# Expert outputs added to the token rows in DRAM by accumulating indirect DMAs, in a graph, attention and expert layer

## The chip, the cores and the metric

One core of a Trainium2 chip runs the kernel. The metric is the device time of one execution in microseconds (us). Before the change it is 5018.44 us, the median of 3 runs (5017.83 to 5028.82).

## The reference

6250 tokens (nodes) of 256 features pass through a graph convolution of three layers and a linear attention, and then through a mixture of 8 experts, of which the change touches the last step alone:

```python
logits = xt @ Wr + br                      # xt: the layer-normed tokens, [6250, 256]
top_p, top_idx = jax.lax.top_k(jax.nn.softmax(logits), 2)
weights = top_p / top_p.sum(axis=-1, keepdims=True)
xe = xn[None] * ln_g[:, None] + ln_b[:, None]
h = gelu(einsum('end,edh->enh', xe, W1) + b1[:, None])
y = einsum('enh,ehd->end', h, W2) + b2[:, None]
out = (weights[:, :, None] * take_along_axis(transpose(y, (1, 0, 2)), top_idx[:, :, None], 1)).sum(1)
x = x + out
```

Each token goes to two of the 8 experts, and the two results, weighted by its gates, are added to its row. All of it is float32.

## The kernel before, in words

The tokens are 49 tiles of 128 rows (NT = 49, the last one of 106 rows), held in SBUF in `nodes`. The graph and attention stages take most of the time and are the same in both kernels. The expert stage sorts the tokens' copies by expert into blocks of 256 rows (BT). An expert's rows fill whole blocks; with these inputs there are 53 blocks in all. The block numbers at which experts begin are in `blk_no`, so the loops over blocks have bounds read at run time on every engine.

The stage goes like this:

- **Slots.** VectorE computes for each token its two gates and its two slots, that is, row numbers in the DRAM tensor `routed_in`. It signals `slots_ready` (L1413). Rows of no token go to dump rows behind the slots.
- **Scatter** (L1417 `spread` on VectorE, L508 `scatter` on GpSimd). For each tile VectorE copies the two slot columns to `sidx` and writes the normalized rows to a staging tile `st`, of which there are two. GpSimd issues two indirect DMAs per tile (L512), which write the 128 rows of 1024 bytes to their slots. VectorE may write a staging tile again only when both DMAs from it have landed (L1418). GpSimd loads the weights of experts 0 and 1 and the rows of `b2` ahead of the scatter. `routed_in` is filled with zeros at the start of the kernel (L335).
- **Blocks.** SP loads the 256 rows of a block to `xs` (L382) when TensorE has turned the block before. TensorE turns the rows (L846, `turn_rows`, in the middle of the block before), VectorE scales them by the expert's layer norm (L1434, `rows_in`), TensorE multiplies them with W1 (L831, `up`), ScalarE applies GELU (L1016), TensorE multiplies with W2 (L838, `down`), VectorE adds b2 (L1442, `rows_out`) and SP stores the 256 rows to `routed_out` (L386). SP issues the store of a block ahead of the load of the block after the next.
- **Weights** (L501, L502). Two sets lie in SBUF. GpSimd loads the next set, two DMAs of 1024 KB, when TensorE has finished the last block of the expert that used it.
- **Fetch and combine** (L527 `fetch` on GpSimd, L1464 `ask` and L1454 `combine` on VectorE). When all blocks are stored, GpSimd gathers for each tile the rows of both experts from `routed_out` by two indirect DMAs (L531), VectorE multiplies them by their gates and adds them to the tile of `nodes` (L1459, L1461), and SP stores the tile to the output (L394). Two tiles are in flight.

All DMAs of GpSimd are in one queue and all those of SP in another, each issued in the order of the program.

Of the kernel before, what the change touches and what calls it, by code (L numbers as in the profile page):

```python
# [7 lines left out]
ALU = mybir.AluOpType  # L8
# [28 lines left out]
def gps_layer(nc, x, src, dst, gnn_W, gnn_b, Wqkv, ln1_g, ln1_b, mix_W1, mix_b1, mix_W2, mix_b2,  # L37
# [39 lines left out]
    LEAST = -(-2 * N // BT)  # L77
    NE = NT * NX


    adj = nc.dram_tensor("adj", (NT, P, NT * P), F16, kind="Internal").ap()
    routed_in = nc.dram_tensor("routed_in", (SLOTS + 2 * P, D), F32, kind="Internal").ap()
    routed_out = nc.dram_tensor("routed_out", (SLOTS, D), F32, kind="Internal").ap()

    with ExitStack() as ctx:
# [129 lines left out]
        take1 = sb("take1", [P, NT], I32)  # L215
        take2 = sb("take2", [P, NT], I32)
# [10 lines left out]
        xs = abuf[:, 0:2 * D].rearrange("p (a n) -> p a n", a=2)  # L227
# [3 lines left out]
        hs, hT, st = (abuf[:, 3584 + i * 2 * D:3584 + (i + 1) * 2 * D].rearrange("p (s n) -> p s n", s=RING) for i in range(3))  # L231
# [21 lines left out]
        dve_past = sem("dve_past"); pe_past = sem("pe_past"); pool_past = sem("pool_past")  # L253
# [36 lines left out]
        f_idx = sem("f_idx"); f_got = [sem(f"f_got{s}") for s in range(RING)]; f_vo = sem("f_vo")  # L290
        f_ready = sem("f_ready"); f_out = [sem(f"f_out{s}") for s in range(RING)]
# [14 lines left out]
        def _(sp):  # L306
            sp.sem_inc(b_out, 16)
            for s in range(RING):
                sp.sem_inc(f_out[s], 16)
                sp.sem_inc(a_out[s], 16)  # L310
# [23 lines left out]
            zr = zeros[:, 0:D].unsqueeze(1).broadcast_to([P, NBLK * BT // P + 2, D])  # L334
            sp.dma_start(routed_in.rearrange("(a p) d -> p a d", p=P), zr).then_inc(zero_out, 16)  # L335
# [37 lines left out]

            sp.wait_ge(slots_ready, 1)
            sp.wait_ge(zero_out, 32)
# [16 lines left out]
            def store(t, s, rows_=P):  # L392
                sp.wait_ge(f_ready, t + 2)
                sp.dma_start(out[bass.ds(t * P, rows_), :], st[0:rows_, s, :]).then_inc(f_out[s], 16)  # L394
            with sp.Fori(0, NT // 2) as i:
                store(2 * i, 0)
                store(2 * i + 1, 1)
            store(NT - 1, 0, LAST)
            for s in range(RING):
                sp.wait_ge(f_out[s], 16 * (USES[s] + 1))  # L400
# [3 lines left out]
        def _(pool):  # L404
# [10 lines left out]
            pool.memset(halves[:, :], -0.5)  # L415
            c.link(pool.iota(dump[:, :], [[0, NT]], base=SLOTS, channel_multiplier=1, allow_small_or_imprecise_dtypes=True))
# [78 lines left out]
            pool.wait_ge(zero_out, 32)  # L495
# [12 lines left out]
            def scatter(t, s, before_):  # L508
                pool.wait_ge(r_xs, t + 1)
                pool.sem_inc(pool_past, 1)  # L510
                for k in range(2):
                    pool.indirect_dma_start(  # L512
                        out=routed_in, out_offset=bass.IndirectOffsetOnAxis(ap=sidx[:, s, k:k + 1].bitcast(U32), axis=0),
                        in_=st[:, s, :], in_offset=None).then_inc(scat[s], 16)
# [3 lines left out]
            with pool.Fori(1, NX // 2) as i:  # L518
                weights(2 * i, 0)
                weights(2 * i + 1, 1)  # L520


            total = pool.value_load(blk_no[0:1, NX:NX + 1], min_val=NX, max_val=NBLK)
            pool.wait_ge(b_out, total * 16 + 16)
            pool.sem_inc(pool_past, 1)

            def fetch(t, s, before_):  # L527
                pool.wait_ge(f_idx, t + 1)
                pool.sem_inc(pool_past, 1)
                for k, to in ((0, hs), (1, hT)):  # L530
                    pool.indirect_dma_start(  # L531
                        out=to[:, s, :], out_offset=None, in_=routed_out,
                        in_offset=bass.IndirectOffsetOnAxis(ap=sidx[:, s, k:k + 1].bitcast(U32), axis=0)
                    ).then_inc(f_got[s], 16)
            by_two(pool, fetch)
# [485 lines left out]
        def _(dve):  # L1021
# [10 lines left out]
            dve.sem_inc(f_ready, 1)  # L1032
            dve.memset(dst_i, NO_NODE).then_inc(raw_clear, 1)
            dve.memset(src_i, -1).then_inc(raw_clear, 1)
            dve.memset(zeros[:, :], 0.0)
            dve.memset(ones16[:, :], 1.0)
# [465 lines left out]
```

## Time and profile before

| | |
|---|---|
| median of 3 runs | 5018.44 us |
| the profiled execution, its own time | 5026.15 us |
| its span in the trace | 5024.5 us |
| TensorE busy | 4160.3 us, 83% |
| VectorE busy | 2498.8 us, 50% |
| GpSimd busy | 480.2 us, 10% |
| DMA, mean over the span | 85 GB/s |

Engines are named PE (TensorE matmul), PEld (TensorE weight load), DVE (VectorE), ACT (ScalarE), POOL (GpSimd) and SP. A timeline row gives the start in us, the length in us, the engine, the line of the kernel, the operation, what is written and read, and a count; in brackets stands the idle time of the engine ahead of it and what ended that. Landing of a DMA is counted from its issue.

### The profile page before, as it was taken

The numbers are of one execution on the slowest core, as the hardware profiler recorded it, in microseconds if no ns is written. First come the engines' busy times: TensorE is split into PE (matmuls) and PEld (weight loads), VectorE is DVE, ScalarE is ACT, GpSimd is POOL, SyncE is SP. The second block draws the span as 40 slices with busy tenths as digits, with TensorE's granted clock in tenths as the row PEclk, the third lists the DMA queues.
The fourth block names the chain that finished last, engine by engine and source line by source line (L and its number), as shares of the span: only waits on it lengthen the run. The fifth ranks groups of instructions, "written<-read, shape, count | busy, mean of one in ns | idle before, by whom it ended". The sixth has DMA issues, their size and how long they took to land. (4 is left out here: it accounts for less than half of the span.)

```text
span 5024.5 us, 91346 instructions
## 1 busy us (share of the span) xinstructions
PE 4160.3 (83%) x27769; PEld 3098.4 (62%) x27770; DVE 2498.8 (50%) x8110; ACT 1098.8 (22%) x2360; POOL 480.2 (10%) x631
## 2 busy tenths in 40 slices
PE   4968888888887779999899995999998079999960
PEld 3923333333333438888688884999997068888850
DVE  7999988888888772111311112555556211111113
ACT  1001222222223340000200002333332023333320
POOL 1000000000000000000000000232323610000015
PEclk7589888888888879999899997999999589999985
DMA  7000011111111123343233332333332312111123
GB/s 212 0 0 26 38 51 51 51 51 51 51 58 58 77 90 128 129 141 133 100 141 135 134 141 87 110 120 115 117 118 71 121 48 69 52 50 50 54 60 116
DMA packets 141416, 427.50 MB, mean 85 GB/s; under 512 B 25829, under 2 KB 85180, under 8 KB 134986
## 3 DMA queue, kind: packets, MB, share of 16 engines
q1 hardware_dynamic: 124346, 376.39, 21.0%
q0 software_dynamic: 16256, 49.93, 3.0%
q10 hardware_dynamic: 784, 0.79, 0.1%
q8 instruction: 18, 0.29, 0.0%
q14 instruction: 12, 0.10, 0.0%
HBM read 298.46 MB, written 128.59 MB: 85 GB/s over the span
## 5 line engine op out<-in xcount | busy, mean ns | idle before, releaser
L758 PE MATMUL bank<-xbuf,abuf 128*128 128x256 f16 (+1 forms) x7203 | 1620.9, 274 | 19.8 <-DMA abuf<-adj 11.3
L760 PE MATMUL bank<-xbuf,abuf 128*128 128x256 f16 x7203 | 1615.9, 273 | 0.1
L1181 DVE TENSOR_SCALAR xbuf<-xbuf 128x392 f16<-128x392 f16 x3264 | 1086.6, 374 | 0.0
L718 PE MATMUL bank<-xbuf 128*128 128x392 f16 x3264 | 971.0, 393 | 110.6 <-DVE xbuf L1181 101.5
L758 PEld LDWEIGHTS bank<-xbuf,abuf 128*128 128x128 f16 x7203 | 700.6, 97 | 144.1 <-issue 19.4
L718 PEld LDWEIGHTS bank<-xbuf 128*128 128x128 f16 x3264 | 329.8, 106 | 705.5 <-DVE xbuf L1181 620.7
L760 PEld LDWEIGHTS bank<-xbuf,abuf 128*128 128x128 f16 x7203 | 699.7, 97 | 104.4 <-issue 1.0
L1178 DVE TENSOR_TENSOR xbuf<-xbuf 128x256 f16<-128x256 f16 x1632 | 461.5, 283 | 204.9 <-issue 123.2
L925 ACT ACTIVATE abuf<-bank 128x392 f16<-128x392 f32 x784 | 326.3, 503 | 1043.9 <-PE bank L722 1043.9
L831 PE MATMUL bank<-abuf,xbuf 128*128 x1696 | 432.9, 383 | 11.3 <-issue 9.9
L838 PE MATMUL bank<-xbuf,abuf 128*128 128x256 f32 x1696 | 436.5, 385 | 0.0
L1147 DVE TENSOR_REDUCE ymax<-prod (+1 forms) x147 | 61.0, 415 | 638.8 <-ACT prod L900 638.8
L831 PEld LDWEIGHTS bank<-abuf,xbuf 128*128 128x128 f32 x1696 | 320.7, 192 | 56.5 <-issue 14.6
L838 PEld LDWEIGHTS bank<-xbuf,abuf 128*128 128x128 f32 x1696 | 316.0, 191 | 60.6 <-ACT abuf L1016 21.0
L1016 ACT ACTIVATE abuf<-bank,fb1col 128x256 f32<-128x256 f32 x424 | 200.7, 473 | 659.6 <-PE bank L831 659.6
L430 POOL TENSOR_TENSOR col<-col,halves 128x1 f32<-128x1 f32 x49 | 26.9, 549 | 2149.2 <-DVE col L1278 2149.2
L1434 DVE TENSOR_SCALAR abuf<-bank,fgcol,fbcol 128x256 f32 (+1 forms) x108 | 53.7, 539 | 351.9 <-PE bank L846 351.9
L1442 DVE TENSOR_TENSOR abuf<-bank,xbuf 128x256 f32<-128x256 f32 x106 | 40.0, 419 | 364.9 <-PE bank L838 364.9
L597 PE MATMUL bank<-abuf 128*128 128x49 f16 x1664 | 168.5, 278 | 47.0 <-DVE abuf L1128 47.0
L896 ACT ACTIVATE hrowT<-bank 128x256 f32<-128x256 f32 x147 | 57.6, 392 | 671.1 <-PE bank L609 671.0
L597 PEld LDWEIGHTS bank<-abuf 128*128 128x128 f16 x1664 | 162.0, 150 | 53.4 <-DVE abuf L1128 52.2
L712 PE MATMUL bank<-zeros 128*128 128x2 f16 x784 | 92.8, 173 | 121.3 <-ACT abuf L925 112.3
(261 smaller groups left out, 3428.6 us busy)
## 6 DMA issues: line engine op xcount, KB each, us to landing
abuf<-adj SPq DMA_DIRECT2D x147, 800.0 KB, 5.9
abuf<-adj SPq DMA_DIRECT2D x147, 768.0 KB, 4.5
adj<-abuf SPq DMA_DIRECT2D x49, 1568.0 KB, 5.2
xbuf<-in_L_ffn_W_dram POOLq DMA_DIRECT2D x16, 1024.0 KB, 7.4
routed_in<-zeros SPq DMA_DIRECT2D x1, 14592.0 KB, 44.6
abuf<-routed_in SPq DMA_DIRECT2D x54, 256.0 KB, 2.7
routed_out<-abuf SPq DMA_DIRECT2D x53, 256.0 KB, 2.2
nodes<-in_x_dram SPq DMA_DIRECT2D x1, 6144.0 KB
```

The source lines that it names most:

```text
L597: mm_ = pe.matmul(psO[:, 0:NT], od_lo[s][:, :, k], od_hi[s][:, :, k], start=False, stop=False)
L712: pe.matmul(windows[b][:, HB:HB + 2], zb[:, 0:P], zb[:, 0:2], start=True, stop=False)
L718: mm_ = pe.matmul(windows[u * PW + b][:, 0:HB], onehot_lo[:, u, :, k], onehot_w[:, u, k, b * HB:(b + 1) * HB], start=False, stop=False)
L758: return pe.matmul(acc[s][:, 0:wide_], a16[:, s, h, :], x_hi[:, h, 0:wide_], start=(h == 0), stop=(h == NT - 1))
L760: return pe.matmul(acc[s][:, 0:D], a16[:, s, h, :], x_lo[:, h, :], start=False, stop=False)
L831: mm_ = pe.matmul(ups[m % 4][:, 0:BT], w_up[s][:, c_, m * P:(m + 1) * P], xeT[:, bass.ds(b % 2, 1), c_, :], start=(c_ == 0), stop=(c_ == H ...
L838: mm_ = pe.matmul(psY[a][:, 0:D], hidT[:, m, a * P:(a + 1) * P], w_dn[s][:, m, :], start=(m == 0), stop=(m == MH - 1))
L925: act.activation(a16[:, s, :, d0:d0 + 8], windows[b][:, 0:HB].rearrange("p (d n) -> p n d", n=NT), ACT.Copy, scale=0.25).then_inc(win_free ...
L1016: act.activation(hidT[:, m, :], bank[4 + m % 4][:, 0:BT], ACT.Gelu, bias=fb1col[:, bass.ds(e, 1), m:m + 1]).then_inc(b_h, 1)
L1147: dve.tensor_reduce(ymax[:, 0, bass.ds(t, 1)], prod[:, bass.ds(t, 1), :], AX_X, ALU.max)
L1178: dve.tensor_tensor(onehot_lo[:, u, :, :], iota_lo2, sl_pair[:, bass.ds(q_, 1), :].broadcast_to([P, P, CK]), ALU.is_equal)
L1181: dve.tensor_scalar(onehot_w[:, u, k, :], iota_w, w_base[:, bass.ds(t * WPT + g * WB + u, 1)], key[:, bass.ds(q_ + k, 1)], ALU.add, ALU.is ...
```

## The change

The table of rows in DRAM gets two more columns (DR = 258): the number of the token and its gate for this expert. They are scattered with the row and come back with the block. Dump and unused slots name rows behind the last token. A new DRAM tensor `sums` begins with the tokens' rows. For each block VectorE multiplies the result by the gates, and GpSimd adds the two halves of 128 rows to the rows of `sums` by accumulating indirect DMAs, each waited for before the next is issued. The weights of an expert two ahead are loaded by GpSimd behind the adds of the expert that used that set. When all blocks are added, SP copies `sums` to the output by one DMA. `routed_out`, the fetch, the combine and the stores by tile go.

```diff
+    routed = nc.dram_tensor("routed", (SLOTS + 2 * P, DR), F32, kind="Internal").ap()
+    sums = nc.dram_tensor("sums", (N + P, D), F32, kind="Internal").ap()
...
-            zr = zeros[:, 0:D].unsqueeze(1).broadcast_to([P, (NBLK - LEAST) * BT // P, D])
-            sp.dma_start(routed_out[LEAST * BT:SLOTS, :].rearrange("(a p) d -> p a d", p=P), zr).then_inc(zero_out, 16)
+            sp.wait_ge(c_tags, 1)
+            zr = blank[:, :].unsqueeze(1).broadcast_to([P, NBLK * BT // P + 2, DR])
+            sp.dma_start(routed.rearrange("(a p) d -> p a d", p=P), zr).then_inc(zero_out, 16)
+            sp.dma_start(sums[N:N + P, :], zeros[:, 0:D]).then_inc(sums_in, 16)
...
+            sp.wait_ge(n_out, NT + 1)
+            sp.dma_start(sums[0:(NT - 1) * P, :].rearrange("(t p) d -> p t d", p=P), nodes[:, 0:NT - 1, :]).then_inc(sums_in, 16)
+            sp.dma_start(sums[(NT - 1) * P:N, :], nodes[0:LAST, NT - 1, :]).then_inc(sums_in, 16)
             sp.wait_ge(slots_ready, 1)
...
             def load_rows(b):
                 sp.wait_ge(b_T, b + 1)
-                sp.dma_start(xs, routed_in[bass.ds(b * BT, BT), :].rearrange("(a p) d -> p a d", p=P)).then_inc(xs_in, 16)
-            def store_rows(b):
-                sp.wait_ge(b_yc, b + 2)
-                sp.dma_start(routed_out[bass.ds(b * BT, BT), :].rearrange("(a p) d -> p a d", p=P), ys).then_inc(b_out, 16)
+                sp.wait_ge(b_tag, b + 1)
+                sp.dma_start(xs, routed[bass.ds(b * BT, BT), :].rearrange("(a p) d -> p a d", p=P)).then_inc(xs_in, 16)
             load_rows(0)
             with sp.Fori(0, last) as b:
                 load_rows(b + 1)
-                store_rows(b)
...
+            sp.wait_ge(b_added, last + 1)
+            sp.sem_inc(sp_past, 1)
+            sp.dma_start(out, sums[0:N, :]).then_inc(all_out, 16)
+            sp.wait_ge(all_out, 16)
...
             def weights(e, s):
-                if not (isinstance(e, int) and e < RING):
-                    pool.wait_ge(b_y, pool.value_load(blk_no[0:1, bass.ds(e - 1, 1)], min_val=0, max_val=NBLK) + 1)
...
+            pool.wait_ge(sums_in, 48)
+            def add_rows(e):
+                lo = pool.value_load(blk_no[0:1, bass.ds(e, 1)], min_val=0, max_val=NBLK)
+                hi = pool.value_load(blk_no[0:1, bass.ds(e + 1, 1)], min_val=0, max_val=NBLK)
+                with pool.Fori(lo, hi) as b:
+                    pool.wait_ge(b_ys, b + 1)
+                    for a in range(2):
+                        pool.sem_inc(pool_past, 1)
+                        pool.indirect_dma_start(
+                            out=sums, out_offset=bass.IndirectOffsetOnAxis(ap=tag[:, 1, a, 0:1].bitcast(U32), axis=0),
+                            in_=ys[:, a, :], in_offset=None, compute_op=ALU.add).then_inc(b_out, 16)
+                        pool.wait_ge(b_out, b * 32 + 16 * (a + 1))
+                    pool.sem_inc(b_added, 1)
+            with pool.Fori(0, NX // 2 - 1) as i:
+                add_rows(2 * i)
+                weights(2 * i + 2, 0)
+                add_rows(2 * i + 1)
+                weights(2 * i + 3, 1)
+            add_rows(NX - 2)
+            add_rows(NX - 1)
...
             def spread(t, s, before_):
                 dve.wait_ge(scat[s], 32 * before_)
                 copy(sidx[:, s, 0:1], slot1[:, bass.ds(t, 1)])
                 copy(sidx[:, s, 1:2], slot2[:, bass.ds(t, 1)])
-                dve.tensor_scalar(st[:, s, :].unsqueeze(1), nodes[:, bass.ds(t, 1), :], mv[:, bass.ds(t, 1), 0:1], rstd[:, bass.ds(t, 1)],
-                                  ALU.subtract, ALU.mult).then_inc(r_xs, 1)
+                dve.tensor_copy(st[:, s, :, D:D + 1].bitcast(I32), token[:, bass.ds(t, 1)].unsqueeze(1).broadcast_to([P, 2, 1]))
+                copy(st[:, s, 0, D + 1:DR], gate1[:, bass.ds(t, 1)])
+                copy(st[:, s, 1, D + 1:DR], gate2[:, bass.ds(t, 1)])
+                dve.tensor_scalar(st[:, s, :, 0:D], nodes[:, bass.ds(t, 1), :].broadcast_to([P, 2, D]), mv[:, bass.ds(t, 1), 0:1],
+                                  rstd[:, bass.ds(t, 1)], ALU.subtract, ALU.mult).then_inc(r_xs, 1)
...
                                       ALU.mult, ALU.add).then_inc(b_xT, 1)
+                dve.tensor_copy(tag[:, 0, :, :], xs[:, :, D:DR]).then_inc(b_tag, 1)
             def rows_out(b, e):
                 dve.wait_ge(b_y, b + 2)
-                dve.wait_ge(b_out, b * 16 + 16)
                 for a in range(2):
                     ins = dve.tensor_tensor(ys[:, a, :], bank[2 + a][:, 0:D], b2rows[:, bass.ds(e * D, D)], ALU.add)
                 ins.then_inc(b_yc, 1)
+                dve.wait_ge(b_yc, b + 2)
+                for a in range(2):
+                    ins = dve.tensor_scalar(ys[:, a, :], ys[:, a, :], tag[:, 1, a, 1:2], None, ALU.mult)
+                ins.then_inc(b_ys, 1)
+            def move_tags(b):
+                dve.wait_ge(b_added, b + 1)
+                dve.wait_ge(b_tag, b + 2)
+                dve.tensor_copy(tag[:, 1, :, :], tag[:, 0, :, :]).then_inc(tag_moved, 1)
+                dve.wait_ge(tag_moved, b + 1)
...
                 with dve.Fori(lo, hi) as b:
+                    move_tags(b)
                     rows_in(b + 1, dve.value_load(blk_e[0:1, bass.ds(b + 1, 1)], min_val=0, max_val=NX))
                     rows_out(b, e)
```

In the diff the empty lines between functions are left out. Two casts of VectorE (L1409, `take1` and `take2`) go as well.

## Rows read from the trace of the kernel before

**Rows 1.** The page of the profile: busy time by engine.

```profile
PE 4160.3 (83%) x27769; PEld 3098.4 (62%) x27770; DVE 2498.8 (50%) x8110; ACT 1098.8 (22%) x2360; POOL 480.2 (10%) x631
```

**Rows 2.** Three stretches: us, then busy time by engine (instructions), granted clock, DMA share, GB/s.

```profile
3905.80:4049.50 143.70, 0.00 (x0) 0.00 (x0) 31.56 (x141) 0.00 (x0) 94.13 (x98) 0.50 0.33 121
4049.50:4853.77 804.27, 775.14 (x3608) 662.16 (x3608) 92.99 (x212) 277.97 (x528) 9.72 (x12) 0.99 0.16 50
4853.77:5024.50 170.73, 0.00 (x0) 0.00 (x0) 56.11 (x198) 0.00 (x0) 92.97 (x98) 0.51 0.38 114
```

**Rows 3.** Timeline of the scatter, and VectorE's wait in the list of waits.

```profile
3980.32 0.95 POOL L512 DMA_INDIRECT routed_in<-abuf,sidx  x1 [0.65 <-issue]
3981.58 0.96 POOL L512 DMA_INDIRECT routed_in<-abuf,sidx  x1 [0.30 <-issue]
...
3984.12 0.26 DVE L1025 TENSOR_SCALAR sidx<-slot 128x1 int32 x2 [2.11 <-DMA routed_in<-abuf,sidx]
3984.49 0.41 DVE L1421 TENSOR_SCALAR abuf<-nodes,mv,rstd 128x256 f32 x1
3985.72 0.95 POOL L512 DMA_INDIRECT routed_in<-abuf,sidx  x1 [0.65 <-issue]
...
DVE sidx L1025 <- DMA routed_in<-abuf,sidx: 105.0, 46, 16.4
```

**Rows 4.** Timeline of one block between two expert ends.

```profile
4179.08 0.76 DVE L1442 TENSOR_TENSOR abuf<-bank,xbuf 128x256 f32<-128x256 f32 x2 [6.78 <-PE bank L838]
...
4184.76 0.60 PE L846 MATMUL bank<-ident,abuf 128*128 128x128 f32 x4
...
4193.03 1.89 PE L831 MATMUL bank<-abuf,xbuf 128*128 x8
4193.47 0.76 DVE L1442 TENSOR_TENSOR abuf<-bank,xbuf 128x256 f32<-128x256 f32 x2 [6.78 <-PE bank L838]
```

**Rows 5.** The end of an expert: timeline, row load, the block behind, and all such waits.

```profile
4143.59 0.76 DVE L1442 TENSOR_TENSOR abuf<-bank,xbuf 128x256 f32<-128x256 f32 x2 [6.78 <-PE bank L838]
4144.04 0.76 POOL L501 DMA_DIRECT2D xbuf<-in_L_ffn_W_dram  x1 [96.90 <-PE bank L838]
...
4145.45 0.37 SPq L382 DMA_DIRECT2D abuf<-routed_in  x1
...
4154.26 0.86 PE L846 MATMUL bank<-ident,abuf 128*128 128x128 f32 x4 [3.39 <-DMA abuf<-routed_in]
...
4164.69 0.76 DVE L1442 TENSOR_TENSOR abuf<-bank,xbuf 128x256 f32<-128x256 f32 x2 [8.24 <-PE bank L838]
...
abuf<-routed_in SPq DMA_DIRECT2D x1, 256.0 KB, 8.7
...
4155.60:4170.00 14.40, 14.40 (x62) 12.12 (x62) 1.61 (x4) 4.99 (x10) 0.00 (x0) 0.92 0.13 36
...
PE bank L846 <- DMA abuf<-routed_in: 14.9, 5, 3.4
```

**Rows 6.** DMA issues of the whole span: name, engine, operation, count, KB each, us to landing.

```profile
abuf<-routed_in SPq DMA_DIRECT2D x54, 256.0 KB, 2.7
routed_in<-abuf,sidx POOLq DMA_INDIRECT x98, 2.4
abuf<-routed_out,sidx POOLq DMA_INDIRECT x98, 2.8
```

**Rows 7.** The middle of the fill, the last store's rate (5019 to 5024.5 us) and issues.

```profile
56.00:94.00 38.00, 6.42 (x64) 6.19 (x64) 33.36 (x104) 0.00 (x0) 8.22 (x1) 0.50 1.04 347
...
GB/s 0 0 0 0 0 0 0 0 22 22 37 37 45 45 37 37 22 45 45 15 30 37 45 45 60 45 45 45 30 0 0 0 0 0 0 0 0 0 0 0
L394 SPq DMA_DIRECT2D out_dram<-abuf x49: 317/332/367, 4863.7 to 5019.4; - x49
```

**Rows 8.** Last token row, and DMA from 3871 to 3901 us.

```profile
L1233 DVE TENSOR_TENSOR nodes<-tmp,prod x49: 424/425/427, 3166.1 to 3870.7; 128x256 f32 x48, 128x256 f32<-128x256 f32 x1
...
DMA packets 1, 0.01 MB, mean 0 GB/s; under 512 B 0, under 2 KB 0, under 8 KB 0
```

More of the change, by code:

```diff
@@ L214, in gps_layer @@
         slot2 = sb("slot2", [P, NT], I32)
-        take1 = sb("take1", [P, NT], I32)
-        take2 = sb("take2", [P, NT], I32)
+        token = sb("token", [P, NT], I32)
+        blank = sb("blank", [P, DR])
+        tag = sb("tag", [P, 2, 2, 2])
         valid = sb("valid", [P, NT])
@@ L226, in gps_layer @@
         cnt8i = sb("cnt8i", [P, 16], I32)
-        xs = abuf[:, 0:2 * D].rearrange("p (a n) -> p a n", a=2)
+        xs = abuf[:, 0:2 * DR].rearrange("p (a n) -> p a n", a=2)
         xeT = abuf[:, 5120:5120 + 4 * D].rearrange("p (s a n) -> p s a n", s=RING, a=2)
@@ L230, in gps_layer @@
         hidT = abuf[:, 6 * D:6 * D + MH * BT].rearrange("p (m n) -> p m n", m=MH)
-        hs, hT, st = (abuf[:, 3584 + i * 2 * D:3584 + (i + 1) * 2 * D].rearrange("p (s n) -> p s n", s=RING) for i in range(3))
+        st = abuf[:, 3584:3584 + 2 * RING * DR].rearrange("p (s k n) -> p s k n", s=RING, k=2)
         bank = [ctx.enter_context(nc.psum_tensor(f"bank{i}", [P, 512], F32)) for i in range(8)]
@@ L252, in gps_layer @@
         vo = sem("vo"); po = sem("po")
-        dve_past = sem("dve_past"); pe_past = sem("pe_past"); pool_past = sem("pool_past")
+        dve_past = sem("dve_past"); pe_past = sem("pe_past"); pool_past = sem("pool_past"); sp_past = sem("sp_past")
         act_past = sem("act_past")
@@ L289, in gps_layer @@
         b_y = sem("b_y"); b_yc = sem("b_yc"); b_out = sem("b_out")
-        f_idx = sem("f_idx"); f_got = [sem(f"f_got{s}") for s in range(RING)]; f_vo = sem("f_vo")
-        f_ready = sem("f_ready"); f_out = [sem(f"f_out{s}") for s in range(RING)]
+        b_tag = sem("b_tag"); b_added = sem("b_added"); c_tags = sem("c_tags"); tag_moved = sem("tag_moved"); b_ys = sem("b_ys"); sums_in = sem("sums_in"); all_out = sem("all_out"); f_vo = sem("f_vo")
         block = ctx.enter_context(nc.Block())
@@ L389, in _ @@
                 load_rows(b + 1)
-                store_rows(b)
[L392 to L400, printed above, removed]
+            sp.wait_ge(b_added, last + 1)
+            sp.sem_inc(sp_past, 1)
+            sp.dma_start(out, sums[0:N, :]).then_inc(all_out, 16)
+            sp.wait_ge(all_out, 16)
         @block.gpsimd
@@ L415, in _ @@
             pool.memset(halves[:, :], -0.5)
+            pool.iota(token[:, :], [[P, NT]], base=0, channel_multiplier=1)
+            pool.iota(blank[:, D:D + 1].bitcast(I32), [[0, 1]], base=N, channel_multiplier=1).then_inc(c_tags, 1)
             c.link(pool.iota(dump[:, :], [[0, NT]], base=SLOTS, channel_multiplier=1, allow_small_or_imprecise_dtypes=True))
@@ L494, in _ @@
             pool.wait_ge(slots_ready, 1)
[L495 removed]
+            pool.wait_ge(zero_out, 16)
             def weights(e, s):
[L499 to L500 removed]
                 pool.dma_start(w_up[s], ffn_W1[bass.ds(e, 1), :, :].rearrange("e (c p) n -> p (e c) n", p=P)).then_inc(wx_in[s], 16)
@@ L512, in scatter @@
                     pool.indirect_dma_start(
-                        out=routed_in, out_offset=bass.IndirectOffsetOnAxis(ap=sidx[:, s, k:k + 1].bitcast(U32), axis=0),
-                        in_=st[:, s, :], in_offset=None).then_inc(scat[s], 16)
+                        out=routed, out_offset=bass.IndirectOffsetOnAxis(ap=sidx[:, s, k:k + 1].bitcast(U32), axis=0),
+                        in_=st[:, s, k, :], in_offset=None).then_inc(scat[s], 16)
             by_two(pool, scatter)
[L518 to L535, printed above, removed]
+            pool.wait_ge(sums_in, 48)
[18 more added lines that the diff above has]
+            add_rows(NX - 1)
         @block.tensor
@@ L1031, in _ @@
             dve.sem_inc(b_yc, 1)
-            dve.sem_inc(f_ready, 1)
+            dve.sem_inc(b_added, 1)
+            dve.sem_inc(b_tag, 1)
             dve.memset(dst_i, NO_NODE).then_inc(raw_clear, 1)
@@ L1035, in _ @@
             dve.memset(zeros[:, :], 0.0)
+            dve.memset(blank[:, 0:D], 0.0)
+            dve.memset(blank[:, D + 1:DR], 0.0)
             dve.memset(ones16[:, :], 1.0)
@@ L1405, in _ @@
             c.link(dve.tensor_scalar(inv, valid[:, :], -float(P), float(P), ALU.mult, ALU.add))
-            for oh, f, slot, take in ((oh1, f1, slot1, take1), (oh2, f2, slot2, take2)):
+            for oh, f, slot in ((oh1, f1, slot1), (oh2, f2, slot2)):
                 c.link(dve.tensor_tensor(s_a, oh, start_r, ALU.mult))
                 c.link(dve.tensor_reduce(f, te(s_a), AX_X, ALU.add))
-                c.link(dve.tensor_copy(take[:, :], f))
                 if oh is oh2:
@@ L1450, in _ @@
                 with dve.Fori(lo, hi) as b:
+                    move_tags(b)
                     rows_in(b + 1, dve.value_load(blk_e[0:1, bass.ds(b + 1, 1)], min_val=0, max_val=NX))
                     rows_out(b, e)
-            def combine(t, s, before_):
-                dve.wait_ge(f_got[s], 32 * (before_ + 1))
-                dve.wait_ge(f_out[s], 16 * (before_ + 1))
-                k = Chain(dve, f_vo, t)
-                dve.wait_ge(f_ready, t + 1)
-                k.link(dve.scalar_tensor_tensor(out=tmp[:, :], in0=hs[:, s, :], scalar=gate1[:, bass.ds(t, 1)],
-                                                in1=nodes[:, bass.ds(t, 1), :], op0=ALU.mult, op1=ALU.add))
-                dve.scalar_tensor_tensor(out=st[:, s, :], in0=hT[:, s, :], scalar=gate2[:, bass.ds(t, 1)],
-                                         in1=tmp[:, :], op0=ALU.mult, op1=ALU.add).then_inc(f_ready, 1)
-            def ask(t, s, before_):
-                copy(sidx[:, s, 0:1], take1[:, bass.ds(t, 1)])
-                copy(sidx[:, s, 1:2], take2[:, bass.ds(t, 1)]).then_inc(f_idx, 1)
-            ask(0, 0, 0)
-            with dve.Fori(0, NT // 2) as i:
-                ask(2 * i + 1, 1, i)
-                combine(2 * i, 0, i)
-                ask(2 * i + 2, 0, i)
-                combine(2 * i + 1, 1, i)
-            combine(NT - 1, 0, NT // 2)
 _GNN = ("L0_gnn_W", "L0_gnn_b")
```

10 lines of the change are left out of this document (2 added, 8 removed).

## The prediction

> **What bounds the kernel now.** I read the page's busy shares first [rows 1]: TensorE is busy 83% of the span, but that is an average over stages. So I cut the end of the span, the only part that the change touches, into three stretches [rows 2]. In the first, 143.70 us, rows are scattered to the expert blocks and TensorE does nothing. In the second, 804.27 us, the expert blocks run and TensorE is busy 775.14 us: this stretch is TensorE's. In the third, 170.73 us, the finished rows are fetched and combined, and TensorE is idle again. The reader should see that only the second stretch has cover under which work can hide; in the first and the third every added or removed step of the chain counts.
>
> Then the timelines. In the scatter [rows 3] two tiles take 5.40 us (3980.32 to 3985.72). GpSimd works for nearly all of it, yet each pair of issues starts 0.82 us after VectorE's staging write ended, and VectorE itself waited for the landing of the rows two tiles back (105.0 us of waits in all). It is one loop: issue 1.26, landing 2.54 after the second issue began, staging 0.78, hand-over 0.82, together 5.40.
>
> In the blocks [rows 4] one block takes 14.38 us (4179.08 to 4193.47 at VectorE's bias add), and VectorE waited 6.78 us ahead of its bias add, so it has room. At the end of an expert [rows 5] the next weights and the next block's rows are asked for within 1.4 us of each other; the rows land so late that TensorE stands 3.39 us for them, runs slower for a while at a granted clock of 0.92 of full speed behind it, and the block takes 21.10 us (4143.59 to 4164.69). Five such waits are in the trace, 14.9 us of pure waiting. The excess of a block is 6.72 us, five times 33.6. 53 blocks of 14.38 are 762 of the 804 us, so this is most of the other 42; the rest is the first load and the first block.
>
> **The tail.** Removed: 98 gathers, 98 combining VectorE instructions, 98 index copies and 49 stores, with the wait for the last block store: from the last bias add (4853.77) to the end, 170.73 us [rows 2]. In its place, from the same bias add: two adds 0.76, the self-wait about 0.12 and two gate multiplies, 0.80 (nearest, the staging write of one tile at 0.41 each; bounds 0.5 to 1.0), hand-over to GpSimd 0.81, two accumulating DMAs one after the other, then one copy of 6.4 MB.
>
> Call L the time from the start of an accumulating issue to its landing. No row shows one. A plain scatter lands 2.4 us and a gather 2.8 us after issue [rows 6]. An add has to fetch its destination and then write it, so the two bounds are 2.4, all of it overlapped, and 5.2, the one after the other. I take the middle, 3.8, as reads of the two operands should overlap and the write can't. Behind each landing GpSimd needs another 0.81 to issue again, or 0.30 to release the next engine.
>
> The copy from DRAM to DRAM isn't in the trace either. The fill of the routed rows, from 128 partitions, moved 347 GB/s in its middle; the 106 rows of the last store moved about 45 GB/s where they ran best [rows 7]. 106 is 2 times 53 and 45 is near 2/16 of 347, so the row count seems to set how many of 16 engines work. 6250 rows divide by 10: an estimate of 10/16 of 347, 217 GB/s, is 29.5 us. At 347 it would be 18.4 us, at 45 it would be 142 us; I take 29.5, as the last store is the nearest shape with a count not divisible by 16. Issue, receipt and the end add 2.7 us (the last store took 5.1 us from issue to the end, 2.4 of it data at 45 GB/s).
> The Trainium skill ("DMA: Bandwidth & Descriptors", on why a DMA increments its semaphore by 16) says that the engines used are the largest number up to 16 that divides the slowest dimension of both sides; by that, the copy runs on 10 engines, and by its figure for large transfers on all 16, 425 GB/s, it would be 15 us. By that rule the trace agrees for 106 rows: 2 engines' worth.
>
> Tail after: 0.76+0.12+0.80+0.81+3.8+0.81+3.8+0.30+29.5+2.7 = 43.4. Gain 127.3.
>
> **The scatter.** Staging grows by three small VectorE instructions (token and two gates; 0.13 each, as the index copies go) and the normalizing write covers 512 values instead of 256: 0.41 grows to 0.69 if 0.13 of it is fixed, bounds 0.41 and 0.82. Since the loop above is closed by VectorE, this is paid: 0.39+0.28 = 0.67 per round of two tiles, 24 rounds, +16 us. Bounds +9 and +29, the upper one with a landing 0.4 us later, like the gather's, for rows of 1032 bytes. Nothing hides it. Two casts of slots go: -0.4.
>
> **The blocks.** The store of 256 KB per block goes from SP's queue. Added on VectorE: two multiplies and two small tag copies, under 1.3 us of a 14.4 us block in which VectorE works 1.75, 92.99 over 53 [rows 2]; added on GpSimd: 106 accumulating DMAs, 2 per block. Their cost depends on one loop. The tags of a block may be moved only when the adds of the block before are done, and VectorE prepares the next block's input only behind that move. From a bias add this is 0.76+0.12+0.80+0.81+L+0.81+L+0.30+0.25 (tag move and self-wait)+0.50 (first input half) = 4.35+2L, with L 3.8 that is 11.95. TensorE needs the input 13.95 us after the bias add (4179.08 to 4193.03). Slack 2.0 us, so no loss. The adds of block b gate block b+2's start, the preparing of which is bounded over two blocks: each us of L above 4.8 costs one us per block, not two. Late next: the load of the rows behind, which now waits for the tag copy, at about 12.7; it is needed at 20.1 (14.38 and the 5.68 from 4179.08 to 4184.76) and takes 2.7 [rows 4, 6]. Slack 4.7.
>
> At an expert's end the weights are moved behind that expert's last adds on GpSimd's queue, to 11.2 us; two issues, 1.7 us. The row load at 12.7 meets them as now and takes 8.7 us [rows 5]: 21.4. Needed, with the expert switch of 1.2, at 21.3. So the wait of 3.39 and the slow clock behind it shrink to near nothing: -28 of the 33.6 (bounds: nothing gained, all gained). The next adds come behind the weights in the same queue, at most 1.6 us later, inside the slack. New weights are then 1.5 experts or more away from use.
>
> **Costed at nothing:** the store of the token rows to DRAM (6.3 MB, 18 us at 347 GB/s), under the 30 us from the last token row (3870.7) to the slots, in which hardly a DMA runs [rows 8]; without that cover 18 us. SP then only waits for the slots. The start-up fill has rows 8 bytes longer; its first reader is the scatter at 3905.8 [rows 2].
>
> **Sum:** -127.3 +16 -0.4 -28 = -139.7 us. The sum is against the profiled run, 5026.15 us (span 5024.5), which stands 7.7 above the median of 5018.44. On the median: 4878.7.
>
> **The rivals.** (a) *The adds land between 4.8 and 6.8 us.* Then they close the loop over two blocks, and the load collides at the expert ends as now. At 5.2, the upper bound: 53 x 0.4 = 21, 28 not won, tail +2.8: 4931. For it: the destination's read is serial by nature. Against: data per add is 128 KB. Chance 0.17.
> (b) *The row additions are not overlapped within an engine.* Place: the wait of GpSimd on each accumulating DMA. 128 rows over 16 engines are 8 each; if each pays its own round trip, 2.8-0.95 = 1.85 us, L is 0.95+8x1.85 = 15.8, each block 11 us longer, 583 us, and 28 not won: about 5513. This mechanism decides from L = 6.8 on, where 53 x (L-4.8) and the tail have eaten the gain: at 8 us it would be about 5084. Against it: scatters pipeline their 128 rows. Slower, chance 0.08.
> (c) *The final copy falls on one engine*, being one contiguous run: 6.4 MB at 347/16 = 21.7 GB/s is 295 us, total 5144; at the last store's 45 GB/s it would be 4991. Slower, chance 0.04.
> (d) *The collision stays although the adds are fast*, or the scatter goes to its upper bound: 4892 to 4920. Chance 0.15.
> (e) *The copy runs at 347 GB/s* and adds land in 2.4: 4865. Chance 0.16.
>
> **How the numbers follow.** The likeliest case, all as summed, has 0.38 and its own range 4862 to 4895. With (a), (d) and (e), all faster, 0.86 is there; 0.02 more lies within 0.3% (15 us, about what a measurement of this kernel can tell from no change), where (a) and (b) meet. Slower 0.12, from (b) and (c). The range goes from 4850 (e, with all 33.6 won and the scatter at its lower bound, 4852) to 4965 (a, at 5.8): it leaves out (b) and (c).
>
> **What would show it.** Right: a last stretch of about 43 us from the last bias add; accumulating DMAs landing in 3 to 4.5 us; blocks still 14.38 us, TensorE without waits for VectorE's input; scatter rounds of 6.07 us; copy near 217 GB/s. Wrong: TensorE's up-projections waiting for VectorE at every block (rival a or b), 16 or 1 engines in the copy, blocks of 21 us at expert ends, or a scatter loop that GpSimd closes instead.

## The result, and the profile after

The changed kernel takes 4972.23 us (median of 4 runs, 4965.93 to 4977.19) against 5023.23 us (4 runs, 5017.83 to 5028.82) for the kernel before beside it: a ratio of 0.9898, with a 95% interval of 0.9879 to 0.9917. It is faster by about 51 us. The prediction was 4879 us, a gain of 140 from the 5018.44 known then; 4972 lies above its range of 4850 to 4965.

The profiled run took 4977.19 us, with a span of 4975.6. First two lines of its page, the second from the list of DMA queues (packets, MB, share). Then three stretches, cut and laid out as in [rows 2]:

```profile
span 4975.6 us, 91283 instructions
q14 instruction: 128, 1.05, 0.1%
```

```profile
4000.95:4161.06 160.11, 0.00 (x0) 0.00 (x0) 53.24 (x282) 0.00 (x0) 95.36 (x98) 0.50 0.30 108
4161.06:4942.69 781.63, 767.43 (x3608) 657.79 (x3608) 138.69 (x423) 278.38 (x528) 172.81 (x116) 0.99 0.27 52
4942.69:4975.60 32.91, 0.00 (x0) 0.00 (x0) 1.37 (x4) 0.00 (x0) 3.10 (x2) 0.53 0.66 202
```

The last stretch is 32.91 us where it was 170.73. But the first begins at 4000.95, where it began at 3905.80: the kernel had already lost 95 us before anything that the prediction had looked at. Between four marks (GpSimd's first request for weights once the slots are known, the first bias add, the last bias add, the end) the whole difference can be laid out, in us of the profiled runs:

| from | to | before | after | difference | forecast |
|---|---|---|---|---|---|
| start | slots | 3901.62 | 3996.49 | +94.9 | 0 |
| slots | first bias add | 170.01 | 186.26 | +16.3 | +16 |
| first | last bias add | 782.14 | 759.94 | -22.2 | -28 |
| last bias add | end | 170.73 | 32.91 | -137.8 | -127 |
| start | end | 5024.5 | 4975.6 | -48.9 | -140 |

So the three stages of the change gave 143.7 us, close to the forecast, and 94.9 went in a stage whose code nobody touched. It is the building of the adjacency tiles, from about 290 to 1860 us in the kernel before, a loop of VectorE with TensorE behind it. The lists of waits from 500 to 1900 us (us in total, times, longest) show it, of before:

```profile
DVE xbuf L1178 <- issue: 120.6, 106, 3.7
```

and after, where that line is L1175:

```profile
DVE xbuf L1175 <- issue: 194.4, 117, 5.6
```

"issue" is time in which VectorE waited for no engine and no DMA that the profile shows, and it grew from 120.6 to 194.4 us, with the longest gap going from 3.7 to 5.6 us, while VectorE's instructions in these 1400 us fell from 4372 to 4176. This window cuts the loop off, which ends later after than before. The page has it for the whole loop (last number: us of "issue"), before and after:

```profile
L1178 DVE TENSOR_TENSOR xbuf<-xbuf 128x256 f16<-128x256 f16 x1632 | 461.5, 283 | 204.9 <-issue 123.2
L1175 DVE TENSOR_TENSOR xbuf<-xbuf 128x256 f16<-128x256 f16 x1632 | 483.1, 296 | 292.8 <-issue 214.6
```

That is 91.4 us more of "issue", nearly all of the 94.9 that were lost. The timeline of the kernel after, VectorE alone, has such a gap where one turn of the outer loop ends and the next begins, 5.01 us; in the middle of the loop, gaps of 4.2 to 5.6 us follow each other every 65 us or so, once in each turn:

```profile
857.65 0.42 DVE L1144 TENSOR_REDUCE ymax<-prod  x1
857.98 0.42 DVE L1145 TENSOR_REDUCE ymax<-prod  x1
863.41 0.29 DVE L1175 TENSOR_TENSOR xbuf<-xbuf 128x256 f16<-128x256 f16 x1 [5.01 <-issue]
863.62 0.85 DVE L1178 TENSOR_SCALAR xbuf<-xbuf 128x392 f16<-128x392 f16 x2
```

And a queue of fetched instructions has grown. In the page's list of DMA queues (packets, MB, share) of the kernel before it is

```profile
q14 instruction: 12, 0.10, 0.0%
```

and after 128 packets, 1.05 MB. 113 of the fetches lie between 500 and 1990 us, about five in each turn of VectorE's outer loop; in the kernel before there are 3. One of the fetches after falls inside the gap shown, between 860 and 862 us. The page's other queue of instructions, q8, has 18 packets in both. The chain that ended last has "issue" at 4% in both pages, so that view alone does not show it.

The rest of the profile after is as foreseen in kind. The timeline of one block of the kernel after (L1441 is the bias add, L1445 the multiply, L518 the accumulating DMA, L1451 the move of the tags, L1433 the input scaling), answering to [rows 4]:

```profile
4182.75 0.76 DVE L1441 TENSOR_TENSOR abuf<-bank,xbuf 128x256 f32<-128x256 f32 x2 [6.57 <-PE bank L832]
4183.54 0.62 DVE L1445 TENSOR_SCALAR abuf<-abuf,tag 128x256 f32<-128x256 f32 x2
4184.97 1.61 POOL L518 DMA_INDIRECT sums<-abuf,tag  x1 [26.41 <-DVE abuf L1445]
4189.64 1.58 POOL L518 DMA_INDIRECT sums<-abuf,tag  x1 [3.06 <-DMA sums<-abuf,tag]
...
4193.58 0.17 DVE L1451 COPY tag<-tag 128x4 f32<-128x4 f32 x1 [9.43 <-POOLq L522]
4194.91 0.99 DVE L1433 TENSOR_SCALAR abuf<-bank,fgcol,fbcol 128x256 f32 x2 [1.16 <-issue]
...
4196.87 1.89 PE L825 MATMUL bank<-abuf,xbuf 128*128 x8
4197.19 0.76 DVE L1441 TENSOR_TENSOR abuf<-bank,xbuf 128x256 f32<-128x256 f32 x2 [1.21 <-PE bank L832]
```

Its timeline from the last bias add on, L390 being the copy to the output:

```profile
4942.69 0.75 DVE L1441 TENSOR_TENSOR abuf<-bank,xbuf 128x256 f32<-128x256 f32 x2 [1.31 <-PE bank L832]
4943.48 0.62 DVE L1445 TENSOR_SCALAR abuf<-abuf,tag 128x256 f32<-128x256 f32 x2
4945.07 1.55 POOL L518 DMA_INDIRECT sums<-abuf,tag  x1 [8.39 <-DVE abuf L1445]
4949.56 1.55 POOL L518 DMA_INDIRECT sums<-abuf,tag  x1 [2.94 <-DMA sums<-abuf,tag]
4953.24 0.63 SPq L390 DMA_DIRECT2D out_dram<-sums  x1
```

And its DMA issues, with the median us to landing last, as in [rows 6]:

```profile
routed<-abuf,sidx POOLq DMA_INDIRECT x98, 2.5
sums<-abuf,tag POOLq DMA_INDIRECT x106, 3.8
out_dram<-sums SPq DMA_DIRECT2D x1, 6250.0 KB, 22.0
```

An accumulating DMA is issued in 1.55 us and lands 3.8 us after the issue began, where the scatter has 2.4 [rows 6]. The tag is moved 10.83 us behind the bias add, the input of the next block begins at 12.16 and TensorE needs its first half at 14.12, so 1.4 us were to spare (the first half of the input takes 0.5). This block takes 14.44 us, nearly all others between expert ends 14.38 or 14.39 as before. The copy to the output landed in 22.0 us.

### The profile page after: what moved, and what is told of

Same layout as the page of the kernel before. It is cut to its first block and busy times, and to the rows that moved or that the text cites. A ratio compares the mean times of both kernels' runs of the same rounds, so it can differ in the third digit from the quotient of the medians.

```text
span 4975.6 us, 91283 instructions
## 1 busy us (share of the span) xinstructions
PE 4174.5 (84%) x27769; PEld 3092.0 (62%) x27770; DVE 2517.9 (51%) x8274; ACT 1099.3 (22%) x2360; POOL 554.3 (11%) x641
## 3 DMA queue, kind: packets, MB, share of 16 engines
q14 instruction: 128, 1.05, 0.1%
## 5 line engine op out<-in xcount | busy, mean ns | idle before, releaser
L712 PE MATMUL bank<-xbuf 128*128 128x392 f16 x3264 | 993.0, 401 | 192.0 <-DVE xbuf L1178 185.5
L1178 DVE TENSOR_SCALAR xbuf<-xbuf 128x392 f16<-128x392 f16 x3264 | 1109.8, 387 | 3.3 <-issue 1.0
L1175 DVE TENSOR_TENSOR xbuf<-xbuf 128x256 f16<-128x256 f16 x1632 | 483.1, 296 | 292.8 <-issue 214.6
L1451 DVE COPY tag<-tag 128x4 f32<-128x4 f32 x53 | 9.0, 171 | 487.4 <-POOLq L522 486.4
L518 POOL DMA_INDIRECT sums<-abuf,tag x106 | 165.5, 1561 | 596.7 <-DVE abuf L1445 418.4
L706 PE MATMUL bank<-zeros 128*128 128x2 f16 x784 | 94.1, 173 | 121.7 <-ACT abuf L919 113.3
```

The costliest lines, as they stand in the source:

```text
L518: pool.indirect_dma_start(out=sums, out_offset=bass.IndirectOffsetOnAxis(ap=tag[:, 1, a, 0:1].bitcast(U32), axis=0), in_=ys[:, a, :], in_o ...
L706: pe.matmul(windows[b][:, HB:HB + 2], zb[:, 0:P], zb[:, 0:2], start=True, stop=False)
L712: mm_ = pe.matmul(windows[u * PW + b][:, 0:HB], onehot_lo[:, u, :, k], onehot_w[:, u, k, b * HB:(b + 1) * HB], start=False, stop=False)
L1175: dve.tensor_tensor(onehot_lo[:, u, :, :], iota_lo2, sl_pair[:, bass.ds(q_, 1), :].broadcast_to([P, P, CK]), ALU.is_equal)
L1178: dve.tensor_scalar(onehot_w[:, u, k, :], iota_w, w_base[:, bass.ds(t * WPT + g * WB + u, 1)], key[:, bass.ds(q_ + k, 1)], ALU.add, ALU.is ...
```

## Experiments: where the 95 us went

In all of these the build loop itself stays as it is; what changes is how many of VectorE's instructions stand ahead of it. The listing of the built program, not printed here, has the loop of 276 instructions at place 183 of VectorE's program before and 186 after: the change adds two clears and a net of one semaphore start ahead of it.

**The loop put back,** to place 182: two clears go to GpSimd, and two semaphore starts of VectorE to a place behind the loop.

```diff
-            dve.sem_inc(b_added, 1)
-            dve.sem_inc(b_tag, 1)
...
-            dve.memset(blank[:, 0:D], 0.0)
-            dve.memset(blank[:, D + 1:DR], 0.0)
...
+            pool.memset(blank[:, 0:D], 0.0)
+            pool.memset(blank[:, D + 1:DR], 0.0)
             pool.iota(token[:, :], [[P, NT]], base=0, channel_multiplier=1)
...
+            dve.sem_inc(b_added, 1)
+            dve.sem_inc(b_tag, 1)
             dve.wait_ge(b2_in, 16)
```

> The changed kernel, with VectorE's two clears of the blank row given to GpSimd and its two semaphore starts moved behind the slots, so that VectorE's adjacency-build loop stands one instruction earlier than in the kernel before instead of three later. Theory A (the place of that loop in VectorE's program decides whether instructions are fetched anew in each turn; in the changed kernel 116 more fetches of 8 KB stand in the trace than before, nearly all between 500 and 1970 us): the last token row comes back from 3966 to about 3871 us, the fetches fall from 128 to about 12, and the time falls by 90 to 97 us, to about 4878. Theory B (the build is slower because of something else that the change brings: other tile addresses, the longer zero fill, another chip state): the last token row stays near 3966 us and the time near 4972.

4877.55 us (4876.02 to 4882.73) against 5023.94: ratio 0.9709, interval 0.9693 to 0.9726. The last token row's instruction now starts at 3866.2 us (3966.0 in the changed kernel, 3870.7 in the kernel before [rows 8]), and by the page the added fetches are gone:

```profile
span 4875.4 us, 91283 instructions
q14 instruction: 13, 0.11, 0.0%
```

In the expert stage only the two semaphore starts were moved in, and it takes as long as before them. The build stage gave back all of the 95 us.

**The kernel before, made slow by three idle instructions.**

```diff
             dve.sem_inc(c_vec, 1)
+            for _ in range(3):
+                dve.sem_inc(dve_past, 1)
```

> The kernel before, with three idle semaphore increments on VectorE at its start and nothing else. Theory A: the build loop stands where it does in the changed kernel, so the time rises by 90 to 97 us, to about 5115, with about 128 instruction fetches, and the last token row comes near 3966 us. Theory B: nothing changes, 5018 to 5025 us.

5115.38 us (5110.68 to 5116.61), ratio 1.0179 (1.0162 to 1.0196): 91 us lost with nothing else changed. So tile addresses and the longer fill aren't needed for it, nor is GpSimd's program, which the run before had changed too. The page's line of the instruction queue:

```profile
q14 instruction: 127, 1.04, 0.1%
```

**Thirty instead of three, before and after.** The same lines with `range(30)`.

> The kernel before with thirty idle semaphore increments instead of three. If what counts is which boundary of a fetched block the loop of 276 instructions lies across, moving it by another 27 takes it to a place where it needs no third block again: about 5020 us and some 12 fetches. If what counts is only the number of instructions ahead of the loop, it is as slow as with three, or slower: 5115 or more. Theory B: 5018 to 5025 as well, so it is told apart from A only together with the run with three.

> The changed kernel with thirty idle semaphore increments on VectorE at its start. Theory A with block boundaries: fast again in the build, about 4878 us, though it has more instructions than the changed kernel. Theory A without boundaries, or theory B: 4972 us or more.

5036.47 us (ratio 1.0024, 1.0015 to 1.0034) and 4890.14 us (ratio 0.9733, 0.9717 to 0.9749), with 13 and 14 fetches. More instructions ahead of the loop, and it is fast again: it is the place that counts, not the number. Both are some 12 us slower than the kernel that they are to be compared with (5023.94 and 4877.55 us). In the profiled run of the second some 7 of them come in the build loop, with "issue" unchanged there (122.4 us against 121.7); what makes them stays open.

**How wide the bad stretch is.** The same lines on the kernel before, with 1, 2, 16 and 25, and then 6, 9 and 12 increments, one run each, on other chips. The kernel before took 5023.64 us beside the first four and 5027.27 us beside the last three.

> The kernel before with one idle semaphore increment on VectorE at its start. The build loop becomes slow somewhere between none and three more. Slow shows as about 127 instruction fetches and 5115 us, fast as about 12 and 5024. I have no ground to say which of one, two or three it is.

> The same with two. Slow if the run with one is slow; otherwise open.

> The same with sixteen. If the loop of 276 instructions is slow only where it lies across two boundaries of fetched blocks, with blocks of B instructions it is slow at 276 - B - 1 or fewer neighbouring places out of B. Two fetches of 8 KB follow each other in the trace, and with 64 bytes per instruction that is B = 256 and 19 places: from one to three more up to nineteen to twenty-one more. So sixteen more is slow: 5115 us, about 127 fetches. If only three more or so is a bad place, it is fast.

> The same with twenty-five. By the same count of 19 places it is behind the bad stretch: about 5030 us, about 12 fetches. If the stretch is wider than 19 places (smaller room for fetched code), it is slow. The Trainium skill (Runtime: NRT & Kernel Launch, Instruction fetch mechanics) gives blocks of 256 instructions and room for two; by that it is fast.

> The kernel before with six idle semaphore increments on VectorE at its start. Two and three more are slow, sixteen more is fast, so the bad stretch is 2 to 14 places wide, not 19. If it is a boundary effect of a loop somewhat shorter in fetched code than in the listing, the stretch is one unbroken piece: six slow (5115 to 5120 us, about 127 fetches) unless it ends before. If badness is a matter of single places, six can be anything and the three runs need not be ordered.

> The same with nine. By one unbroken stretch: slow only if six is slow.

> The same with twelve. By one unbroken stretch: slow only if six and nine are slow; fast if the stretch is under 11 places.

| more ahead | 0 | 1 | 2 | 3 | 6 | 9 | 12 | 16 | 25 | 30 |
|---|---|---|---|---|---|---|---|---|---|---|
| us | 5024 | 5022.65 | 5120.24 | 5115.38 | 5100.03 | 5103.41 | 5151.85 | 5026.82 | 5023.52 | 5036.47 |
| fetches | 12 | 12 | 127 | 127 | 129 | 128 | 128 | 13 | 13 | 13 |

All five places tried from two to twelve more are slow, and both below two and all from sixteen on are fast. If the places between are alike, it is one stretch of 11 to 14 places, and at its near edge a single instruction decides; the far edge lies between twelve and sixteen. That is how a boundary of fetched code would act; the runs show the slow places and the fetches, the boundary itself is argued from them. My count of 19 places is wrong. It took the listing's 276 instructions for the fetched ones, but the trace has register operations of this loop as FUSED_REGOPS, so fetched code and listing may differ; this was not settled. Nor was it shown where in the fetched code the listing begins, so the count says nothing of where the stretch should lie. Within the stretch the cost goes from 73 us (six more, against 5027.27 on the same chip) to 125 us (twelve), over 24 turns of two tiles 3.0 to 5.2 us per turn, and why it varies stays open too.

The Trainium skill (Runtime: NRT & Kernel Launch, Instruction fetch mechanics) has it that code comes in blocks of 256 instructions, of which two are held at a time, and that a taken branch to a block outside these must wait for the fetch. The runs agree in kind: at a slow place VectorE's gap and some five fetches come back in every turn of the loop. By its figures and the listing the stretch would be an estimated 19 places, where the runs show 14 at most.

## Experiments: the terms of the forecast

**The collision at an expert's end,** on the kernel before alone.

```diff
-                    pool.wait_ge(b_y, pool.value_load(blk_no[0:1, bass.ds(e - 1, 1)], min_val=0, max_val=NBLK) + 1)
+                    pool.wait_ge(b_out, pool.value_load(blk_no[0:1, bass.ds(e - 1, 1)], min_val=0, max_val=NBLK) * 16 + 16)
```

> The kernel before, in which GpSimd asks for an expert's weights only when the last block of the expert that used that set has been stored, some 3 us later, and so behind the load of the next rows. If the changed kernel won its 22 us between the first and the last bias add (782.1 to 759.9 us) by no longer letting weights and rows collide, the blocks of 21 us at expert ends become 15.8 to 16.4 us here too and the time falls by 20 to 30 us, to about 4998. If it won them otherwise (no block stores), the time stays within 5 us.

5000.33 us, ratio 0.9953 (0.9936 to 0.9969), 24 us won. From the first bias add to the last it is 759.74 us, as in the changed kernel. The timeline at the end of the first expert (against [rows 5]):

```profile
4140.05 0.76 DVE L1442 TENSOR_TENSOR abuf<-bank,xbuf 128x256 f32<-128x256 f32 x2 [6.78 <-PE bank L838]
4141.92 0.37 SPq L382 DMA_DIRECT2D abuf<-routed_in  x1
4143.85 0.76 POOL L501 DMA_DIRECT2D xbuf<-in_L_ffn_W_dram  x1 [100.30 <-DMA routed_out<-abuf]
...
4147.13 0.60 PE L846 MATMUL bank<-ident,abuf 128*128 128x128 f32 x4
...
4155.84 0.76 DVE L1442 TENSOR_TENSOR abuf<-bank,xbuf 128x256 f32<-128x256 f32 x2 [6.76 <-PE bank L838]
```

The rows are asked for ahead of the weights, TensorE turns them without a wait, and the block takes 15.79 us instead of 21.10. So this gain needs no accumulation: one changed wait brings it to the old kernel too. The changed kernel comes by it another way. There the rows are still asked for behind the weights, here at the end of the first expert:

```profile
4266.29 0.79 POOL L492 DMA_DIRECT2D xbuf<-in_L_ffn_W_dram  x1 [3.21 <-DMA sums<-abuf,tag]
4268.13 16.35 SPq L383 DMA_DIRECT2D abuf<-routed  x2
...
4276.35 0.60 PE L840 MATMUL bank<-ident,abuf 128*128 128x128 f32 x4
```

The rows landed in 5.3 us here and in 7.1 to 7.4 at the five other ends with weights to load, against 2.7 in most blocks. But they are asked for 8.2 us before TensorE turns them, where the old kernel asked 5.4 us before TensorE was ready for them (4145.45 [rows 5], with TensorE's wait of 3.39 us beginning at 4150.87), as the load no longer stands behind a block's store in SP's queue.

**A third add in each block,** on the kernel with the loop put back.

```diff
-                        pool.wait_ge(b_out, b * 32 + 16 * (a + 1))
+                        pool.wait_ge(b_out, b * 48 + 16 * (a + 1))
+                    pool.sem_inc(pool_past, 1)
+                    pool.indirect_dma_start(
+                        out=sums, out_offset=bass.IndirectOffsetOnAxis(ap=tag[:, 1, 1, 0:1].bitcast(U32), axis=0),
+                        in_=zeros[:, 0:D], in_offset=None, compute_op=ALU.add).then_inc(b_out, 16)
+                    pool.wait_ge(b_out, b * 48 + 48)
```

> The changed kernel with the build loop put back (first run), and a third accumulating DMA per block, which adds zeros to the rows of the second half and is waited for like the others. It costs 4.7 us of chain (3.8 to the landing, 0.8 to 0.9 to issue again). In the trace of the changed kernel the chain leaves 1.4 us of room, so it comes 3.3 us late. By my prediction lateness is spread over two blocks: 1.6 us per block, blocks of about 16.0 us, +86 us, plus up to 20 at expert ends: 4964 to 4985. The rival, that each block pays all of it: 17.7 us per block, +173 us, about 5050. If the adds had more room than I read, less than 40 us.

5057.6 us (5057.1 to 5063.25), 180 more than its base of 4877.55. The rival holds and my reading falls. Between expert ends most blocks take 17.4 to 18.0 us. The timeline shows why (input scaling L1436, tag copy L1439, bias add L1444):

```profile
4311.06 1.54 POOL L525 DMA_INDIRECT sums<-zeros,tag  x1 [2.99 <-DMA sums<-abuf,tag]
...
4315.02 0.17 DVE L1454 COPY tag<-tag 128x4 f32<-128x4 f32 x1 [13.74 <-POOLq L529]
4316.35 1.00 DVE L1436 TENSOR_SCALAR abuf<-bank,fgcol,fbcol 128x256 f32 x2 [1.16 <-issue]
4317.09 2.52 PE L832 MATMUL bank<-abuf,xbuf 128*128 x8 [2.81 <-DVE abuf L1436]
4317.26 0.16 DVE L1439 COPY tag<-abuf 128x4 f32<-128x4 f32 x1
4317.33 0.75 DVE L1444 TENSOR_TENSOR abuf<-bank,xbuf 128x256 f32<-128x256 f32 x2
...
4332.58 0.17 DVE L1454 COPY tag<-tag 128x4 f32<-128x4 f32 x1 [13.85 <-POOLq L529]
4333.91 0.99 DVE L1436 TENSOR_SCALAR abuf<-bank,fgcol,fbcol 128x256 f32 x2 [1.16 <-issue]
4334.66 1.99 PE L832 MATMUL bank<-abuf,xbuf 128*128 x8 [1.30 <-DVE abuf L1436]
4334.82 0.16 DVE L1439 COPY tag<-abuf 128x4 f32<-128x4 f32 x1
4334.89 0.75 DVE L1444 TENSOR_TENSOR abuf<-bank,xbuf 128x256 f32<-128x256 f32 x2
```

The bias add of the finished block starts 0.07 us after the tag copy, each time: in VectorE's order it stands behind the next block's input, and that stands behind the wait for the adds. So the finished block cannot be taken up early, and the next adds start late by the whole delay. It is a loop over one block, bias add to bias add, 17.56 us here. I had let the bias add start when TensorE was done, as it does while nothing is late.

**Plain writes instead of accumulation,** on the kernel with the loop put back. It leaves out the sum over experts and with the token's row.

```diff
-                            in_=ys[:, a, :], in_offset=None, compute_op=ALU.add).then_inc(b_out, 16)
+                            in_=ys[:, a, :], in_offset=None).then_inc(b_out, 16)
```

> The same base with the accumulation left out of the two indirect DMAs of a block: they overwrite the token's row, so the sum over experts and with the residual is not formed. It prices the accumulation: issue 1.55 to 0.96 us, landing 3.8 to 2.4 us. If the blocks hide the adds, as I hold, only the two adds in the tail count: -3 us, 4874 to 4876. If the adds take something from the blocks by sharing DMA engines or memory, 10 us or more are won.

4875.81 us (4873.25 to 4886.85) against 4877.55 for the base: no difference that these runs can tell, and 759.81 us between the bias adds as with accumulation. An issue falls to 0.96 us, and the second of a pair follows the first after 3.17 us instead of 4.5 (tail of this run, against the one of the kernel after, above):

```profile
4843.16 0.96 POOL L520 DMA_INDIRECT sums<-abuf,tag  x1 [10.23 <-DVE abuf L1443]
4846.33 0.96 POOL L520 DMA_INDIRECT sums<-abuf,tag  x1 [2.21 <-DMA sums<-abuf,tag]
4848.86 0.63 SPq L390 DMA_DIRECT2D out_dram<-sums  x1
```

Accumulation costs 1.3 to 1.4 us per DMA (landing 2.4 instead of 3.8), hidden beside TensorE's block in all but the last two.

**Four staging tiles for the scatter,** on the same base. The staging tile, the slot columns and the landing semaphores become four; the loops go over four tiles a turn.

```diff
-        st = abuf[:, 3584:3584 + 2 * RING * DR].rearrange("p (s k n) -> p s k n", s=RING, k=2)
+        st4 = [abuf[:, o:o + 2 * DR].rearrange("p (k n) -> p k n", k=2) for o in (3584, 3584 + 2 * DR, 0, 2 * DR)]
...
-            by_two(pool, scatter)
+            with pool.Fori(0, NT // 4) as i:
+                for s in range(4):
+                    scatter(4 * i + s, s, i)
+            scatter(NT - 1, 0, NT // 4)
```

> The same base with four staging tiles for the scatter instead of two. By my prediction the loop of 6.07 us per two tiles is closed by VectorE's staging and the landing, with GpSimd idle for 1 us of it; with four tiles GpSimd's issues alone should bound it, 4 x 1.27 = 5.07 us, 24 rounds: -24 us, about 4853. If GpSimd's issues are what bounds it already, the time stays within 3 us of 4878.

4854.72 us (4850.11 to 4857.78), ratio 0.966 (0.9644 to 0.9676): 23 us under its base, and the fastest kernel of this study. GpSimd's issues now follow each other without a pause for staging:

```profile
3954.87 0.96 POOL L505 DMA_INDIRECT routed<-abuf,sidx  x1 [0.30 <-issue]
3956.14 0.96 POOL L505 DMA_INDIRECT routed<-abuf,sidx  x1 [0.30 <-issue]
3957.40 0.96 POOL L505 DMA_INDIRECT routed<-abuf,sidx  x1 [0.30 <-issue]
```

Two tiles take 5.07 us in most rounds, four issues of 1.27: now GpSimd's issues bound the scatter.

## Why the prediction was wrong, point by point

- **The step that failed is the cut of the span.** I called the end of the span "the only part that the change touches", cut it from 3905.8 us on, and put the build loop, like the other code ahead of that cut, at nothing without a reason. Three instructions on VectorE at the start of the program cost 95 us in a loop that runs from 290 to 1860 us. Shown by taking them away (4878) and by adding three idle ones to the kernel before (5115). No rival named this. With the loop moved out of the slow stretch the kernel is at 4877.55 us, where 4879 had been forecast. That the two are 1 us apart is in part luck: the gain is 146.4 us against 5023.94, where 139.7 was forecast against 5018.44, and the sum's misses below go both ways.
- **The tail:** -137.8 against -127.3. The adds landed in 3.8 us as taken; that was a guess at the middle of 2.4 and 5.2, and no row bore it. The multiplies took 0.62, not 0.80. The term that was mis-sized is the copy: 29.5 us of data were taken from the row count of the last store (106 rows). The trace of the kernel after has 144 packets for it, and this stretch of 15 us in its middle (last number: GB/s):

```profile
4957.00:4972.00 15.00, 0.00 (x0) 0.00 (x0) 0.00 (x0) 0.00 (x0) 0.00 (x0) 0.50 1.06 347
```

  At 347 GB/s, 6.4 MB are 18.4 us, the upper end of the rates bounded. Of the 144 packets 16 are under 512 bytes, so the 6.4 MB went as 128 pieces of some 50 KB, not as rows, and the DMA share of 1.06 says that all 16 engines were busy. The Trainium skill's rule on the number of engines (DMA: Bandwidth & Descriptors, on why a DMA increments its semaphore by 16), taken by the 6250 rows, gave 10. It goes by the slowest dimension as the instruction carries it; that this would be the 6250 rows was my assumption, and the packets speak against it.
- **The scatter:** +16.3 against +16. Its loop is closed by staging and landing, as read: four tiles took 23 us away. The size is partly luck. The 512-value write took 0.55, not 0.69; the token copy 0.17 each, not 0.13; so the staging of a tile grew by less than the 0.67 forecast, yet rounds of two tiles grew from 5.40 to between 5.9 and 6.3 us. A scatter landed in 2.5 us instead of 2.4; what else the rounds lost was not taken apart.
- **The blocks:** no loss, as said, and 1.4 us of room instead of 2.0: the register operations ahead of the input scaling, 1.16 us of "issue", had been left out. The claim that lateness is spread over two blocks is wrong, and with it rival (a)'s price: the run with a third add shows that each block is late by the full excess. It didn't decide the time, since 3.8 leaves room.
- **The expert ends:** -22.2 against -28. All that the collision cost is gone, though weights and rows still meet, as forecast; I had put its full size at 33.6 by taking the worst of the five for each (21.10, where the others are 20.52, 20.87, 20.89 and 19.18) and 14.38 for what remains, where the switch of experts leaves 15.8 to 16.4.
- **Rival (c)** has a slip: its second price, 4991 us, is below 5018, though it is counted as slower.
- **The cover** for storing the token rows held: in the changed kernel they are stored from 3966.5 us and the slots come 30 us later.

## What to carry to other kernels

Before costing a change by the stage it touches, compare the code ahead of every long loop on each engine: VectorE's loop of 276 instructions had fast and slow places here, and two instructions at the start of the program moved it from one to the other. Look at the instruction queues and at "issue" gaps at a loop's turn in the profile after; if they have grown, test with idle instructions before explaining anything else. And when an engine waits for a chain, read what stands behind the wait in its own order before saying how far lateness spreads.

## What the hardware showed that was not expected

- 3 idle semaphore increments on VectorE cost 91 us, 12 cost about 125, and 16 or 25 nothing that one run can tell. The slow places tried reach from 2 to 12 more, with about 115 more instruction fetches of 8 KB at each.
- An accumulating indirect DMA of 128 rows of 1 KB into DRAM: issue 1.55 us and landing 3.8 us after it began, where a plain one to the same rows has 0.96 and 2.4.
- A copy of 6.4 MB from DRAM to DRAM runs at 347 GB/s, the rate of the fill from SBUF [rows 7].
